# Post-norm transformer layer: weight copies in three goes, a third place for projection results, later weight sums

**Profile.** One profiled execution on the slowest core, in us unless ns is written; L12 is line 12 of the kernel. 1 busy time (PEld: TensorE's weight loads), 2 busy tenths in 40 slices (PEclk: granted clock), 3 DMA queues, 4 the chain that ended last, 5 costly groups with the idle time before them and its releaser, 6 DMA issues.

```text
span 1258.5 us, 30570 instructions
## 1 busy us (share of the span) xinstructions
PE 1190.6 (95%) x11482; PEld 952.6 (76%) x11482; DVE 998.3 (79%) x1857; ACT 1026.1 (82%) x2009; POOL 974.9 (77%) x650
## 2 busy tenths in 40 slices
PE   9798999899999999969999999999999999999898
PEld 8586887788777778758788787787787887877653
DVE  3487887797988997758888898898898888888643
ACT  3587888877878888869899899898998998999530
POOL 2577888667887889868889888898888888989332
PEclk9898999999999999979999999999999999999999
DMA  7969896865598686854174453432473534420300
GB/s 242 261 182 256 245 234 205 248 166 162 183 276 262 203 250 184 264 125 107 35 172 122 107 135 86 121 105 62 112 171 94 127 89 116 104 66 17 105 1 34
DMA packets 129810, 189.97 MB, mean 151 GB/s; under 512 B 13120, under 2 KB 70720, under 8 KB 129280
## 3 DMA queue, kind: packets, MB, share of 16 engines
q1 hardware_dynamic: 129664, 188.02, 54.2%
HBM read 133.57 MB, written 54.39 MB: 149 GB/s over the span
## 4 chain that ended last, share of the span: by engine, by line
PE 58%; ACT 18%; issue 8%; DVE 7%; DMA 6%; SPq 2%; ACTq 0%; POOL 0%; POOLq 0%; DVEq 0%
PE psum L447 14%; PE psum L460 13%; PE psum L473 10%; ACT e L675 9%; PE psum L505 7%; ACT mixT L683 5%; PE psum L555 4%; DVE nmax L849 3%; PE psum L618 3%; PE psum L530 3%; DMA qk_parts<-p_out_hi 2%; PE psum L629 2%; DMA v_st<-v_rows 1%; PE psum L542 1%; ACT f_th L735 1%
## 5 line engine op out<-in xcount | busy, mean ns | idle before, releaser
L849 DVE TENSOR_REDUCE nmax<-psum 128x1 f32<-128x1024 f32 x512 | 623.9, 1219 | 139.5 <-PE psum L460 137.1
L675 ACT ACTIVATE e<-psum,nmax 128x1024 f32<-128x1024 f32 x512 | 582.5, 1138 | 82.4 <-DVE nmax L849 78.1
L1125 POOL TENSOR_TENSOR e<-e 128x1024 f32<-128x1024 f32 x254 | 603.4, 2376 | 21.2
L1122 POOL TENSOR_SCALAR e<-e,coef 128x1024 f32<-128x1024 f32 x254 | 284.5, 1120 | 176.4 <-DVE coef L860 173.4
L460 PE MATMUL psum<-k_st,q_st 96*128 96x512 f32 x1024 | 365.1, 438 | 36.9 <-ACT e L675 36.4
L683 ACT ACTIVATE mixT<-psum 128x512 f32<-128x512 f32 x512 | 318.7, 623 | 47.9 <-PE psum L473 45.4
L473 PEld LDWEIGHTS psum<-ident,e 128*128 128x128 f32 x2048 | 259.6, 142 | 70.6 <-issue 2.8
L473 PE MATMUL psum<-ident,e 128*128 128x128 f32 x2048 | 311.6, 275 | 0.7 <-ACT mixT L683 0.7
L460 PEld LDWEIGHTS psum<-k_st,q_st 96*128 96x128 f32 x1024 | 172.6, 194 | 82.3 <-ACT e L675 41.8
L505 PE MATMUL psum<-mixT,v_st 128*32 128x128 f32 x4096 | 140.6, 279 | 6.1 <-DMA v_st<-v_rows 6.1
L505 PEld LDWEIGHTS psum<-mixT,v_st 128*32 128x32 f32 x4096 | 105.9, 111 | 28.3 <-issue 24.2
(11 more groups left out here) (116 smaller groups left out, 1268.4 us busy)
## 6 DMA issues: line engine op xcount, KB each, us to landing
k_st<-qk_parts SPq DMA_DIRECT2D x189, 256.0 KB, 5.1
q_st<-qk_parts SPq DMA_DIRECT2D x189, 128.0 KB, 3.0
q_raw<-in_wff SPq DMA_DIRECT2D x48, 352.0 KB, 4.3
qk_parts<-p_out_lo SPq DMA_DIRECT2D x64, 256.0 KB, 2.6
qk_parts<-p_out_hi SPq DMA_DIRECT2D x64, 256.0 KB, 3.3
p_w_raw<-in_w SPq DMA_DIRECT2D x40, 256.0 KB, 5.7
v_st<-v_rows SPq DMA_DIRECT2D x16, 512.0 KB, 5.6
w_ternary<-q_tern SPq DMA_DIRECT2D x24, 176.0 KB, 5.2
```

The costliest lines, as they stand in the source:

```text
L675: nc.scalar.activation(e[:, n % E_RING, a, :], score_bank[a].rearrange("p b k -> p (b k)"), ACT.Exp, bias=nmax[:, a, n % 2:n % 2 + 1], acc ...
L849: nc.vector.tensor_reduce(nmax[:, a, n % 2:n % 2 + 1], score_bank[a], axis=AX.XY, op=ALU.max, negate=True).then_inc(maxed[a], 1)
L1122: nc.gpsimd.tensor_scalar(e[:, n % E_RING, 1, :], e[:, n % E_RING, 1, :], coef[:, n % SUMS:n % SUMS + 1], 1.0, ALU.mult, ALU.mult).then_in ...
L1125: nc.gpsimd.tensor_tensor(e[:, n % E_RING, 0, :], e[:, n % E_RING, 0, :], e[:, n % E_RING, 1, :], ALU.add).then_inc(blended_pool, 1)
```

**Timings so far.**

| what | value |
|---|---|
| median of 3 runs | 1255.41 us (1253.77 to 1257.96) |
| profiled execution, its own time | 1260.25 us |
| span of the profile | 1258.5 us |
| PE (matmul) busy | 1190.6 us, 95% |
| ACT (ScalarE) busy | 1026.1 us, 82% |
| DVE (VectorE) busy | 998.3 us, 79% |
| POOL (GpSimd) busy | 974.9 us, 77% |
| DMA traffic | 189.97 MB, mean 151 GB/s |

**Task.**

```python
q1, k1, q2, k2, v = (heads(x @ w.T) for w in (q1_w, k1_w, q2_w, k2_w, v_w))     # 16 heads of 32
attn1 = softmax(q1 @ k1.T / sqrt(32)); attn2 = softmax(q2 @ k2.T / sqrt(32))
x = layernorm(x + ((attn1 - lam * attn2) @ v) @ o_w.T)      # lam: one number per head
s = mean(abs(w)); wq = clip(round(w / s), -1, 1) * s        # for w1, w3 (1365x512) and w2 (512x1365)
x = layernorm(x + (silu(x @ w1q.T) * (x @ w3q.T)) @ w2q.T)
```

**Modification.** The three copies of ternary weights are issued in units 99, 102 and 105 instead of all in unit 99. The ring for projection results gets three places instead of two; it keeps its size in memory, since value projections now share `out_hi` and `out_v` is gone. The 24 sums run in units 13 to 36 instead of 5 to 28, their total in slot 39 instead of 31, and the 24 ternary chunks start at unit 44 instead of 36 and come 8 in 15 units instead of 8 in 18, so that the last still starts in unit 87. A chunk's comparison waits for the ternary operation of the chunk before.

```diff
+OUT_RING = 3
-TOTAL_SLOT = 31
+TOTAL_SLOT = 39
...
-        self.out_hi = sb("p_out_hi", [P, 2, 512], F32R)
-        self.out_lo = sb("p_out_lo", [P, 2, 512], F32R)
-        self.out_v = sb("p_out_v", [P, 2, 512], F32)
+        self.out_hi = sb("p_out_hi", [P, OUT_RING, 512], F32R)
+        self.out_lo = sb("p_out_lo", [P, OUT_RING, 512], F32R)
...
-    stored = [sem(f"p_stored{r}") for r in range(2)]
+    stored = [sem(f"p_stored{r}") for r in range(OUT_RING)]
...
         act.wait_ge(product, p + 1)
-        if p >= 2:
-            act.wait_ge(stored[p % 2], 32 * (p // 2))
+        if p >= OUT_RING:
+            act.wait_ge(stored[p % OUT_RING], 32 * (p // OUT_RING))
...
         dve.wait_ge(raw_in[n % 3], 16 * (n // 3 + 1))
+        if k:
+            dve.wait_ge(ternary, k)
         nc.vector.tensor_scalar(tern.below[:], tern.raw[:, n % 3, :], half[:, w, 1:2], None, ALU.is_lt).then_inc(compared, 1)
...
-    def load_ffn_weights(sp):
-        sp.wait_ge(product, len(JOBS))
-        for r in range(2):
-            sp.wait_ge(stored[r], 32 * len(JOBS) // 2)
-        for m, w in ((0, 2), (1, 1)):
-            sp.dma_start(ffn.w13[:, m].rearrange("p c f -> p (c f)"), wq[w]).then_inc(w13_in, 16)
-        sp.dma_start(ffn.w2[:].rearrange("p c d -> p (c d)"), wq[0]).then_inc(w2_in, 16)
+    def load_ffn_weights(sp, k):
+
+        if k == 0:
+            sp.wait_ge(product, len(JOBS))
+            for r in range(OUT_RING):
+                sp.wait_ge(stored[r], 32 * len(range(r, len(JOBS), OUT_RING)))
+        if k < 2:
+            sp.dma_start(ffn.w13[:, k].rearrange("p c f -> p (c f)"), wq[2 - k]).then_inc(w13_in, 16)
+        else:
+            sp.dma_start(ffn.w2[:].rearrange("p c d -> p (c d)"), wq[0]).then_inc(w2_in, 16)
...
-            if u == FFN_AT:
-                load_ffn_weights(sp)
+            for k in range(3):
+                if u == FFN_AT + 3 * k:
+                    load_ffn_weights(sp, k)
...
 def sum_at(k):
-    return 5 + k
+    return 13 + k
...
 def tern_at(k):
-    return TOTAL_SLOT + 5 + 9 * k // 4
+    return TOTAL_SLOT + 5 + 15 * k // 8
```

More of the change, by code:

```diff
@@ L195 @@
 class Projections:
-    SIZE = 4 * 3 * KC * S + 4 * 3 * W_RING * KC * P + 4 * 3 * 2 * 512
+    SIZE = 4 * 3 * KC * S + 4 * 3 * W_RING * KC * P + 4 * 2 * OUT_RING * 512
     def __init__(self, nc, ctx):
@@ L707, in take_hi @@
         act.wait_ge(product, p + 1)
-        if p >= 2:
-            act.wait_ge(stored[p % 2], 32 * (p // 2))
+        if p >= OUT_RING:
+            act.wait_ge(stored[p % OUT_RING], 32 * (p // OUT_RING))
         if m == MATS:
-            nc.scalar.activation(proj.out_v[:, p % 2, 0:256], bank[:, 0:256], ACT.Copy).then_inc(got_hi, 1)
+            nc.scalar.activation(proj.out_hi[:, p % OUT_RING, 0:256].bitcast(F32), bank[:, 0:256], ACT.Copy).then_inc(got_hi, 1)
         else:
-            nc.scalar.activation(proj.out_hi[:, p % 2, :], bank, ACT.Copy,
+            nc.scalar.activation(proj.out_hi[:, p % OUT_RING, :], bank, ACT.Copy,
                                  scale=SCORE_SCALE if m % 2 == 0 else 1.0).then_inc(got_hi, 1)
@@ L888, in take_lo @@
         if m == MATS:
-            nc.vector.tensor_copy(proj.out_v[:, p % 2, 256:512], bank[:, 256:512]).then_inc(got_lo, 1)
+            nc.vector.tensor_copy(proj.out_hi[:, p % OUT_RING, 256:512].bitcast(F32), bank[:, 256:512]).then_inc(got_lo, 1)
         else:
-            nc.vector.scalar_tensor_tensor(proj.out_lo[:, p % 2, :], bank, SCORE_SCALE if m % 2 == 0 else 1.0,
-                                           proj.out_hi[:, p % 2, :].bitcast(F32), ALU.mult, ALU.subtract).then_inc(got_lo, 1)
+            nc.vector.scalar_tensor_tensor(proj.out_lo[:, p % OUT_RING, :], bank, SCORE_SCALE if m % 2 == 0 else 1.0,
+                                           proj.out_hi[:, p % OUT_RING, :].bitcast(F32), ALU.mult, ALU.subtract).then_inc(got_lo, 1)
     def scale_o(dve, s, qn):
@@ L1215, in store_job @@
                 sp.dma_start(qk[b, m, lo, g * P:(g + 1) * P, tb * 512:(tb + 1) * 512],
-                             stage[:, p % 2, :].bitcast(F32)).then_inc(stored[p % 2], 16)
+                             stage[:, p % OUT_RING, :].bitcast(F32)).then_inc(stored[p % OUT_RING], 16)
         else:
@@ L1219, in store_job @@
                 sp.dma_start(vs[b, tb * 512 + c * 256:tb * 512 + (c + 1) * 256, g * P:(g + 1) * P].rearrange("(q p) f -> p q f", p=P),
-                             proj.out_v[:, p % 2, c * 256:(c + 1) * 256].rearrange("p (q f) -> p q f", q=2)).then_inc(stored[p % 2], 16)
+                             proj.out_hi[:, p % OUT_RING, c * 256:(c + 1) * 256].bitcast(F32).rearrange("p (q f) -> p q f", q=2)).then_inc(stored[p % OUT_RING], 16)
     def wait_for_stores(sp, b, g, mats, tbs):
         needed = max(p for p, (jb, jg, m, tb) in enumerate(JOBS) if (jb, jg) == (b, g) and m in mats and tb in tbs)
-        for r in range(2):
-            sp.wait_ge(stored[r], 32 * len(range(r, needed + 1, 2)))
+        for r in range(OUT_RING):
+            sp.wait_ge(stored[r], 32 * len(range(r, needed + 1, OUT_RING)))
     def load_first_stack(sp, p):
@@ L1232, in load_first_stack @@
         tokens = slice(tb * 512, (tb + 1) * 512)
-        sp.wait_ge(stored[p % 2], 32 * (p // 2 + 1))
+        sp.wait_ge(stored[p % OUT_RING], 32 * (p // OUT_RING + 1))
         for slot, lo in enumerate(parts):
```

**Forecast.** Up to about 560 us it took TensorE as the main bound, VectorE close behind, transfers now and then. Copies 6 to 7 us, ring 8, sums nothing, together 14: 1255.4 - 14 = 1241 us, range 1232 to 1252.

**After the run.** Change in run time: -0.70%.

| | before | changed kernel |
|---|---|---|
| median, 5 runs each | 1255.76 us | 1247.32 us |
| lowest to highest | 1253.77 to 1258.18 us | 1244.89 to 1250.21 us |
| ratio, 95% interval | | 0.9930 (0.9909 to 0.9951) |
| profiled execution, its own time | 1260.25 us | 1244.89 us |
| span of the profile | 1258.5 us | 1243.1 us |

The change is 8.4 us faster, where 14 us were forecast. The two profiled executions differ by 15.4 us, more than the medians do: before's, 1260.25 us, is slower than all five of its timed runs, and the changed kernel's is its fastest. So the traces say where time went, and only the timed runs say how much.

What follows compares the result with a forecast made beforehand.

Steps and rivals of the forecast that it cites:

- The copies: Slots 98 to 105: the load of values queues behind three copies, TensorE idles; spreading them saves 6 to 7 us.
- The ring: ScalarE's five waits for stores, 17.1 us in all, vanish with a third place; half counted, 8 us.
- The sums and chunks: First units get lighter, ternary stretch denser on a VectorE with 13 us free in 125; counted nothing, 3 us either way.
- The way to end slower: VectorE has no room for denser chunks, ternary stretch lengthens some 22 us, ending about 1263 us; chance of slower 0.06.

**Why the prediction was right in direction and range, and too large in size.**

The forecast was 14 us faster: 6 to 7 us from copying the feed-forward weights in three goes, 8 us from the third place for projection results, nothing from the later sums. The change measured 8.4 us, and 10.4 us when measured again. The main cause is two gains of about equal size: copies alone 4.9 us (3.1 to 7.0 by its interval), ring alone 4.6 us (2.6 to 6.7). Together without the later sums they measured 9.4 us (7.0 to 11.3), so within the intervals they add.

- **The copies: mechanism right, price too high, 4.9 us for 6 to 7.** The prediction said that the load of attention values queues behind all three copies and that TensorE waits for it. With the copies moved, that load lands in 7.7 us instead of 18.3 and the output projections of slots 98 and 105 stand 27.3 us apart instead of 36.9. With all three copies kept in one go but issued behind the load of values, the gain was no smaller, 7.0 us (4.2 to 8.3 by its interval), and the load landed in 6.2 us: the place in the queue is the cause. The price came from one execution, whose stall was the longest of three. With the ring alone and with the later sums alone, which both left the copies ahead of the load, the same distance was 33.0 and 33.2 us. Without the stall the prediction took the distance to be 29.2 us; it was 27.3 us in three executions and 28.8 us in two. So those stalls cost 4.2 to 5.9 us. The Trainium skill's page "DMA: Bandwidth & Descriptors", section "Queues, rings and completion order", says that each DMA engine consumes descriptors in the order of its ring; the landings behind three copies (15.1 to 18.3 us), one (7.3 to 9.1 us) and none (6.2 us) agree.
- **The ring: this step failed in size, 4.6 us for 8.** The prediction counted half of ScalarE's 17.1 us of waits for stores. All of them vanished, but they have to be taken one by one. 7.7 us lay ahead of 60 us into the run, where the projections of the first attention step are made; the start of unit 12 shows no gain from them (1.6 us later with the ring alone, 0.6 us later in the whole change), while the wait for the next projection weights grew from 5.5 to 9.1 us with the ring alone, and to 11.0 and 8.6 us in two executions of the whole change. The wait of 5.9 us that ends at 119 us is the one that held TensorE, which stood idle for 4.7 us without an exponential and then ran at the low clock (granted 0.51 from 119 to 126 us, 1.00 with the ring alone): the ring alone gained 5.8 us between units 12 and 16. Of that it lost 3.1 us again by unit 24, where VectorE now waited 3.9 us for chunks to sum. Between units 44 and 88, where the last wait of 3.6 us lay, it gained 1.7 us; starts of unchanged units move by up to 1.4 us against the kernel before there.
- **The sums and chunks: nothing in company, as forecast, but not because they do nothing.** Alone they cost 2.9 us (1.1 to 4.2 by the interval). Beside the other two parts they make no difference that the runs can tell: 0.9927 without them, 0.9917 with them. The prediction had both halves of it: the first units get lighter, the ternary stretch denser. It gave no price to either; that the two nearly cancel was not worked out. In the traces the whole change gains 4.0 us more by unit 44 than copies and ring without it (7.6 against 3.6), VectorE's wait for chunks to sum falls from 4.5 to 1.2 us, and the ternary stretch, units 44 to 88, gives it back: it takes 223.0 us in the whole change and 218.1 us in copies and ring without the sums part.
- **The way to end slower** was VectorE running out of room in the denser stretch. It shows at a fraction of the price given: with the later sums and denser chunks alone units 44 to 88 took 6.1 us longer, not the 22 that the prediction gave without working them out, and most of that had been gained ahead of them. TensorE's waits for the low part of attn @ v that VectorE makes, between 250 and 480 us, grew only from 7.2 to 9.5 us in that kernel, and beside the other two parts from 8.3 to 10.6 and 11.2 us in two executions. What the rest of the longer stretch is stays open.

**What to carry to other kernels.**

A transfer that an engine needs soon should be issued ahead of a bulk copy that is needed late; moving the bulk copy behind it is enough, splitting isn't needed. A list of waits is no sum of savings: ask of each wait what ends next after it, and count only those that hold the limiting engine. Size a stall from more than one execution, since the same stall, against the same distance of 27.3 us, was 9.6, 5.9 and 5.8 us in three.

**What the runs showed of the hardware.**

Where TensorE waited, more was lost than the wait's length. In the kernel before it waited 6.1 us for the values, and two output projections seven slots apart stood 9.6 us further apart than in the changed kernel; with the ring alone it waited 3.2 us, and they stood 5.8 us further apart. The granted clock is part of this. The kernel before around the wait, in windows (stretch, length, busy us of PE, PEld, DVE, ACT and POOL with numbers of instructions, granted clock, DMA share, GB/s):

```profile
533.00:539.00 6.00, 3.72 (x19) 2.61 (x20) 4.28 (x6) 6.00 (x13) 5.83 (x4) 1.00 1.04 195
539.00:546.60 7.60, 1.70 (x6) 0.99 (x5) 1.66 (x4) 3.12 (x6) 4.01 (x3) 0.50 0.75 150
546.60:553.00 6.40, 6.21 (x74) 4.75 (x75) 1.70 (x5) 1.69 (x3) 1.42 (x2) 0.53 0.99 238
```

The clock stands at 2.4 GHz until 539 us, with TensorE busy for 3.72 of 6 us, falls to 1.2 GHz there, and stays low through the wait and nearly all of the 6.4 us after it, though TensorE is busy again. So the clock fell 1.7 us before the wait began at 540.7 us; this wait isn't what lowered it. Matmuls ahead of the fall, behind it and behind the wait, in the timeline of the kernel before (start us, us, engine, line, operation):

```profile
527.11 1.08 PE L505 MATMUL psum<-mixT,v_st 128*32 128x128 f32 x32
...
537.78 0.60 PE L473 MATMUL psum<-ident,e 128*128 128x128 f32 x4
...
539.65 1.05 PE L473 MATMUL psum<-ident,e 128*128 128x128 f32 x4
546.79 1.94 PE L505 MATMUL psum<-mixT,v_st 128*32 128x128 f32 x32 [6.08 <-DMA v_st<-v_rows]
```

The 32 matmuls of attn @ v take 1.94 us at the low clock instead of 1.08. In the changed kernel, where TensorE did not wait, windows around the same slots show the full clock:

```profile
521.00:535.00 14.00, 10.42 (x103) 7.37 (x92) 11.81 (x24) 12.92 (x26) 13.38 (x10) 1.00 1.02 276
535.00:549.00 14.00, 12.62 (x126) 9.88 (x123) 10.42 (x19) 12.53 (x25) 12.71 (x9) 1.00 0.92 241
```

The clock can fall here without a wait for the values, too. In the second profiled execution of the changed kernel, where TensorE didn't wait for them either, it was lower for part of the stretch, and the distance was 28.8 us instead of 27.3:

```profile
530.00:540.00 10.00, 8.48 (x93) 6.15 (x91) 5.76 (x11) 8.23 (x15) 8.16 (x6) 0.83 1.04 306
```

The wait for an exponential that the third place removed had such a stretch behind it as well. The first two lines are the kernel before, where TensorE waited 4.7 us until 121.4 us; the third is the ring alone:

```profile
113.00:119.00 6.00, 3.67 (x74) 2.61 (x72) 1.11 (x1) 0.27 (x2) 4.09 (x3) 1.00 1.07 304
119.00:126.00 7.00, 4.63 (x13) 3.76 (x14) 5.21 (x10) 6.31 (x13) 3.18 (x2) 0.51 1.03 310
```

```profile
119.00:126.00 7.00, 7.00 (x39) 5.80 (x38) 5.41 (x9) 6.35 (x14) 6.83 (x5) 1.00 1.04 262
```

The Trainium skill's page "TensorE: Matmul & The Clock Gate", section "What's actually happening", says that the clock has these two levels and that they depend on how busy the array has been; the rows show both levels, at 1.00 and 0.50, and two falls behind stretches in which TensorE was partly idle, busy for 3.72 and 3.67 of 6 us. Not every such stretch was followed by a fall: from 530 to 535 us in the changed kernel TensorE was busy for 3.06 of 5 us, and the clock stayed at 1.00. How the loss beyond the wait splits between the slower clock and the refilling of the other engines was not tried.
